# Self-attention batch by batch on array tiles, with normalised probabilities turned

### What does this kernel compute?

```python
def attention(x, w_qkv, b_qkv, w_o, b_o):
    B, T, D = x.shape
    dh = D // N_HEADS
    qkv = x @ w_qkv + b_qkv
    q, k, v = jnp.split(qkv, 3, axis=-1)
    q = q.reshape(B, T, N_HEADS, dh)
    k = k.reshape(B, T, N_HEADS, dh)
    v = v.reshape(B, T, N_HEADS, dh)
    scores = jnp.einsum('bqhd,bkhd->bhqk', q, k) / jnp.sqrt(jnp.float32(dh)).astype(x.dtype)
    probs = jax.nn.softmax(scores, axis=-1)
    ctx = jnp.einsum('bhqk,bkhd->bqhd', probs, v).reshape(B, T, D)
    return ctx @ w_o + b_o
...
h = x + attention(layer_norm(x, ln1_w, ln1_b), w_qkv, b_qkv, w_o, b_o)
return h + moe_ff(layer_norm(h, ln2_w, ln2_b), w_gate, w1, b1, w2, b2)
```

### What was edited?

Each tile of two batches now has its scores made batch by batch. The array is split into tiles of 32 rows (four heads' features) by 64 columns (the 56 queries of one batch and 8 more), so that the two batches land on partitions 0 to 63 and 64 to 127 of four banks, each with 56 keys for each head; no mask product is left. Maxima, shift and exponential run on 128 partitions by 896 elements in one instruction each. The sum is taken by VectorE from the exponentials, and they are multiplied by its reciprocal (by GpSimd for the first three tiles, by VectorE for the last) before they are turned, in eight turns of 112 columns for each tile. V is projected once for each batch, its keys twice under each other, and a mask zeroes the other head of each pair. The values are products of 16 columns by 56, on four column tiles, and come out already turned; ScalarE copies them out with the bias of V, and the output projection uses two spread weight matrices. Lines of the code before are cut from the larger parts of the diff, since they are printed above.

```diff
@@ -337,10 +333,11 @@
         x = sb("x", [T, NT, D], F32)
         y = sb("y", [T, NT, D], F32)
         z = sb("z", [T, NT, D], F32)
-        v_self = sb("v_self", [T, NT, H, DH + 1], F32)
+        v_self = sb("v_self", [T, NT, D], F32)
         hbuf = sb("hbuf", [T, NT, D], F32)
         yT = sb("yT", [P, TOK], F32)
-        qnf = sb("qnf", [P, TOK], F32)
+        qnf_more = sb("qnf_more", [P, TOK + 8], F32)
+        qnf = qnf_more[:, 0:TOK]
         qn16 = sb("qn16", [P, TOK], F16)
         st = sb("st", [T, NT, 6], F32)
         mv = sb("mv", [T, NT, 2], F32)
@@ -457,6 +454,11 @@
         mixed = (big0[0:T, :, :].rearrange("p a c -> p (a c)")[:, 0:E2 * HD2], weights[0:T, 4096:5120])
         mixed_t = ((o_all[:, 0, :], o_all[:, 1, :]), (yT[:, :], qnf[:, :]))
         s_buf = big0[0:T, 3, :]
+        self_e = [probs[:, t % N_PROBS, :] for t in range(NT)]
+        self_t = [b[0:T, :, :].rearrange("p a c -> p (a c)")[:, 0:8 * P].rearrange("p (a c) -> p a c", c=P) for b in (big1, big2)]
+        self_y = big2[:, 0:2, :].rearrange("p a c -> p (a c)")
+        self_v = [(z, v_self)[b // 4][:, b % 4, :] for b in range(B)]
+        O_BANKS = (4, 7)
         hbuf_T = spare
         qkv = big1[0:T, :, :].rearrange("p a c -> p (a c)")[:, 0:768].rearrange("p (t c) -> p t c", t=NT)
         N_FILLS, N_LATE_FILLS = 5, 2
@@ -646,13 +648,16 @@
                 elif kind == "self":
                     after(pool, "dve", ph, "k")
                     for t in range(NT):
-                        for c in range(4):
-                            if t:
-                                after(pool, "pe", ph, f"s{t - 1}_{c}")
-                            nc.gpsimd.tensor_tensor(big3[:, c, :].rearrange("p (h k) -> p h k", h=4),
-                                                    spare[:, t * T:(t + 1) * T].unsqueeze(1).broadcast_to([P, 4, T]),
-                                                    cst[:, C_BM + 4 * c:C_BM + 4 * c + 4].unsqueeze(2).broadcast_to([P, 4, T]),
-                                                    ALU.mult).then_inc(pool_step, 1)
+                        nc.gpsimd.tensor_tensor(big3[:, t, :].rearrange("p (b h k) -> p b h k", b=2, h=HQ),
+                                                spare[:, t * T:(t + 1) * T].rearrange("p (b k) -> p b k", b=2).unsqueeze(2)
+                                                .broadcast_to([P, 2, HQ, S]),
+                                                cst[:, C_M4:C_M4 + HQ].unsqueeze(1).unsqueeze(3).broadcast_to([P, 2, HQ, S]),
+                                                ALU.mult).then_inc(pool_step, 1)
+                    for t in range(NT - 1):
+                        after(pool, "dve", ph, f"recip{t}")
+                        e = self_e[t].rearrange("p (h k) -> p h k", k=S)
+                        nc.gpsimd.tensor_tensor(e, e, sumh[:, 3, :].unsqueeze(2).broadcast_to([P, H, S]), ALU.mult)\
+                            .then_inc(pool_step, 1)
                 elif kind == "q":
                     def low_parts(part):
@@ -1012,51 +1017,60 @@
                 elif kind == "self":
                     pe.wait_ge(const_in, 16 * N_CONST)
                     after(pe, "act", prior(ph, "turn"), "copied")
...
+                    mm(ps[:, 7, 0:TOK], fw[:, D:2 * D], yT[:, :], start=True, stop=True).then_inc(pe_step, 1)
+                    mm(ps[:, 4, 0:TOK], fw[:, 0:D], yT[:, :], start=True, stop=True).then_inc(pe_step, 1)
+                    after(pe, "act", ph, "doubled")
+                    for b in range(B):
+                        last = mm(ps[0:T, 5 + b // 4, (b % 4) * D:(b % 4 + 1) * D], self_y[:, b * T:(b + 1) * T], fw[:, 2 * D:3 * D], start=True, stop=True)
+                    last.then_inc(pe_step, 1)
+
+                    def self_scores(t):
+
+                        after(pe, "pool", ph, f"kb{t}")
+                        after(pe, "dve", ph, f"shift{t - 1}" if t else "q")
+                        for quad in range(QUADS):
+                            r = slice(32 * quad, 32 * quad + 32)
+                            for half in range(2):
+                                b = 2 * t + half
+                                last = mm(ps[64 * half:64 * half + 64, quad, 0:224], qnf_more[r, b * S:b * S + 64],
+                                          big3[r, t, half * 224:(half + 1) * 224], start=True, stop=True)
+                        last.then_inc(pe_step, 1)
+
+                    def self_turn(t):
+
+                        after(pe, *(("pool", ph, f"mult{t}") if t + 1 < NT else ("dve", ph, f"mult{t}")))
+                        after(pe, *(("act", ph, f"pt{t - 1}") if t else ("dve", ph, "v")))
+                        for p in range(8):
+                            last = nc.tensor.transpose(ps[0:T, 5 + p // 4, (p % 4) * P:(p % 4 + 1) * P],
+                                                       self_e[t][:, p * T:(p + 1) * T], ident)
+                        last.then_inc(pe_step, 1)
+
+                    def self_values(t):
+
+                        after(pe, "act", ph, f"pt{t}")
+                        if t >= 2:
+                            after(pe, "act", ph, f"oc{t - 2}")
+                        for half in range(2):
+                            for p in range(8):
+                                r, j = divmod(p, 4)
+                                last = mm(ps[32 * j:32 * j + 16, O_BANKS[t % 2], r * T + half * S:r * T + (half + 1) * S],
+                                          self_v[2 * t + half][:, p * 16:(p + 1) * 16],
+                                          self_t[t % 2][:, p, 64 * half:64 * half + S], start=True, stop=True)
+                        last.then_inc(pe_step, 1)
+
+                    for t in range(NT - 1):
+                        self_scores(t)
                     for t in range(NT):
...
+                        self_turn(t)
+                        if t == 0:
+                            self_scores(NT - 1)
+                        self_values(t)
                     for t in range(NT):
...
+                        after(pe, "act", ph, f"oc{t}")
+                        for r in range(2):
+                            last = mm(ps[0:T, t, 0:D], o_all[:, r, t * T:(t + 1) * T], fw[:, (3 + r) * D:(4 + r) * D],
+                                      start=r == 0, stop=r == 1)
                         last.then_inc(pe_step, 1)
...
                 elif kind == "gated":
                     gated_pe(pe, ph)
 
@@ -1181,18 +1195,26 @@
                             after(act, "pe", ph, "w_turned")
                             A(spare[0:E, :], ps[0:E, 6, 0:TOK], ACT.Copy).then_inc(act_step, 1)
                 elif kind == "self":
+                    def self_exp(t):
+
+                        after(act, "dve", ph, f"shift{t}")
+                        A(self_e[t], self_e[t], ACT.Exp).then_inc(act_step, 1)
+
+                    after(act, "act", prior(ph, "turn"), "copied")
+                    A(self_y.rearrange("p (b v s) -> p b v s", v=2, s=S),
+                      yT.rearrange("p (b s) -> p b s", s=S).unsqueeze(2).broadcast_to([P, B, 2, S]), ACT.Copy).then_inc(act_step, 1)
+                    for t in range(NT - 1):
+                        self_exp(t)
                     for t in range(NT):
...
+                        if t == 1:
+                            self_exp(NT - 1)
+                        after(act, "pe", ph, f"t{t}")
+                        A(self_t[t % 2], ps[0:T, 5:7, :].rearrange("p a (b c) -> p (a b) c", c=P), ACT.Copy).then_inc(act_step, 1)
+                        after(act, "pe", ph, f"o{t}")
+                        for r in range(2):
+                            last = A(o_all[:, r, t * T:(t + 1) * T], ps[:, O_BANKS[t % 2], r * T:(r + 1) * T], ACT.Identity,
+                                     bias=fb[:, 6 + r:7 + r])
+                        last.then_inc(act_step, 1)
                 elif kind == "gated":
                     A(sm[:, 0, 0:E2], rows[:, R_RB2, E:E + E2], ACT.Exp, scale=-1.0).then_inc(act_step, 1)
                     after(act, "dve", ph, "shift")
@@ -1219,40 +1241,47 @@
             def self_dve(dve, ph):
                 V = nc.vector
                 TT, TS, STT = V.tensor_tensor, V.tensor_scalar, V.scalar_tensor_tensor
...
+                after(dve, "pe", ph, "k")
+                TS(spare[:, :], ps[:, 7, 0:TOK], fb[:, 1:2], None, ALU.add).then_inc(dve_step, 1)
+                after(dve, "pe", ph, "q")
                 TS(qnf[:, :], ps[:, 4, 0:TOK], fb[:, 0:1], float(DH) ** -0.5, ALU.add, ALU.mult).then_inc(dve_step, 1)
...
                 after(dve, "pe", ph, "v")
...
+                for k in range(2):
+                    last = TT((z, v_self)[k][:, :, :].rearrange("p b (h d) -> p (b h) d", d=16),
+                              ps[0:T, 5 + k, :].rearrange("p (a d) -> p a d", d=16),
+                              cst[0:T, C_PM:C_PM + 16].unsqueeze(1).broadcast_to([T, 32, 16]), ALU.mult)
+                last.then_inc(dve_step, 1)
```

(89 more changed lines are left out.)

### Where does the old version spend its time?

The page is one execution under the profiler, slowest core; times in us unless marked ns, Lnnn a source line. Parts: engine busy times, 40 slices in busy tenths (PEclk is TensorE's granted clock), DMA queues, the critical chain, the costliest instruction groups (busy, mean ns, idle before and its releaser), DMA issues.

```text
span 1169.0 us, 46352 instructions
## 1 busy us (share of the span) xinstructions
PE 1076.0 (92%) x20610; PEld 745.6 (64%) x20610; DVE 721.9 (62%) x1851; ACT 634.0 (54%) x852; POOL 228.5 (20%) x189
## 2 busy tenths in 40 slices
PE   6899999799998999999998799999989899999898
PEld 2477677467774566666676356666655567778677
DVE  7778775363227877775313677778568678777222
ACT  3577667232425667667431366766721367777542
POOL 5621110040003111212001622342000131220000
PEclk9899999887999999999998899999989999999999
DMA  5533335600132476677622237767520213341011
GB/s 183 155 86 99 101 85 133 154 1 1 58 105 55 91 174 147 144 168 167 148 73 106 57 69 171 171 143 168 141 70 1 68 37 98 94 103 43 3 55 45
DMA packets 45747, 115.94 MB, mean 99 GB/s; under 512 B 11039, under 2 KB 15100, under 8 KB 45420
## 3 DMA queue, kind: packets, MB, share of 16 engines
q1 hardware_dynamic: 45548, 112.98, 38.1%
HBM read 46.56 MB, written 0.23 MB: 40 GB/s over the span
## 4 chain that ended last, share of the span: by engine, by line
PE 73%; DVE 12%; issue 8%; ACT 3%; POOL 3%; POOLq 0%; DVEq 0%; ACTq 0%
PE ps L721 32%; PE ps L878 11%; PE ps L992 7%; PE ps L861 6%; PE ps L976 6%; DVE mx_part L1394 3%; PE ps L713 2%; DVE klo L1373 2%; PE ps L1048 1%; PE ps L1025 1%; PE ps L839 1%; DVE masked_scores L1390 1%; PE ps L947 1%; DVE y L1581 1%; DVE big L1324 1%
## 5 line engine op out<-in xcount | busy, mean ns | idle before, releaser
L1098 ACT ACTIVATE probs<-ps 125x896 f32<-125x896 f32 x384 | 349.4, 917 | 190.3 <-PE ps L861 100.5
L721 PE MATMUL ps<-khi,qn 128*32 128x500 f16 (+1 forms) x2880 | 278.6, 379 | 23.0 <-DVE mx_part L1394 5.9
L1390 DVE CUSTOM_DVE_ANT_0 masked_scores<-ps,mask_q 112x500 bf16<-112x500 f32 x384 | 243.8, 673 | 88.0 <-PE ps L721 81.4
L878 PE MATMUL ps<-probs,v_aug 125*18 125x112 f32 x6144 | 278.5, 260 | 2.1 <-issue 1.3
L1394 DVE TENSOR_REDUCE mx_part<-ps 128x1 f32<-128x500 f32 x336 | 210.6, 670 | 72.5 <-PE ps L721 72.1
L878 PEld LDWEIGHTS ps<-probs,v_aug 125*18 125x18 f32 x6144 | 171.4, 98 | 90.9 <-issue 57.3
L721 PEld LDWEIGHTS ps<-khi,qn 128*32 128x32 f16 (+1 forms) x2880 | 81.8, 94 | 62.1 <-issue 16.4
L721 PE MATMUL ps<-qb,kq 97*32 97x224 f16 x3072 | 115.4, 260 | 4.9 <-issue 4.8
L861 PEld LDWEIGHTS ps<-qb,kq 125*128 125x128 f16 x1536 | 79.9, 98 | 56.3 <-issue 45.0
L861 PE MATMUL ps<-qb,kq 125*128 125x112 f16 x1536 | 110.5, 215 | 2.0 <-ACT qb L1090 1.5
L721 PE MATMUL ps<-ctxT,kvw 128*32 128x500 f32 (+1 forms) x776 | 102.0, 602 | 7.9 <-DMA xb<-in_xb 7.9
(11 more groups left out here) (244 smaller groups left out, 1128.1 us busy)
## 6 DMA issues: line engine op xcount, KB each, us to landing
ctxT<-in_ctxT SPq DMA_DIRECT2D x32, 750.0 KB, 6.8
kq<-khi SPq DMA_DIRECT2D x128, 187.5 KB, 4.0
weights<-in_moe SPq DMA_DIRECT2D x24, 512.0 KB, 3.8
kq<-khi SPq DMA_DIRECT2D x128, 93.8 KB, 2.4
kq<-klo SPq DMA_DIRECT2D x64, 187.5 KB, 4.3
kq<-mask_q SPq DMA_DIRECT2D x32, 328.1 KB
kq<-klo SPq DMA_DIRECT2D x64, 93.8 KB, 2.4
xw<-in_xw SPq DMA_DIRECT2D x4, 448.0 KB, 4.8
```

The costliest lines, as they stand in the source:

```text
L721: last = mm(out_[m:m + n], weights_[:, m:m + n], moving, start=start, stop=stop)
L878: last = mm(ps[32 * j:32 * j + VW, BANK_PV, r * T:(r + 1) * T], v_aug[0:KK, g % 2, kt, t8, :], probs[0:KK, n % N_PROBS, t8 * T:(t8 + 1) * ...
L1098: A(probs[0:KK, n % N_PROBS, :].rearrange("p (a c) -> p a c", a=2), ps[0:KK, 2 * k:2 * k + 2, 0:448], ACT.Exp).then_inc(exp_done, 1)
L1390: V.tensor_tensor_reduce(out=masked_scores[:, i % 2, :], in0=ps[0:w, bk, 0:KP], in1=mask_q[:, g % 2, k * KP:(k + 1) * KP], scale=1.0, scal ...
```

### How long did it take before?

| | |
|---|---|
| median of 3 runs | 1172.38 us (1168.92 to 1172.7) |
| the profiled execution's own time | 1170.78 us |
| its span | 1169.0 us |
| mean granted TensorE clock | 0.971 |
| TensorE busy | 1076.0 us (92%) |
| VectorE busy | 721.9 us (62%) |
| ScalarE busy | 634.0 us (54%) |
| GpSimd busy | 228.5 us (20%) |
| chain that ended last, share of TensorE | 73% |

### What was expected?

TensorE was taken to bound the self-attention stage. Projections 7.5, softmax steps 8.5, rounds 21 and copy-out 2 made 39 us in place of 52.9, a gain of 14: forecast 1158 us, 1151 to 1167 in 8 of 10 cases.

### Faster or slower?

The edit saved 1.3% of the run time.

The changed kernel took 1154.25 us (median of 4 runs, 1150.54 to 1161.87) against 1170.65 us for the kernel before (4 runs, 1168.7 to 1172.7). The ratio is 0.9866, with a 95% interval of 0.9828 to 0.9905. The profiled execution was the slowest of the four: 1161.87 us, span 1160.1 us.

A forecast was written before the change was run, and what follows sets the result against it.

The forecast's parts named there:

- TensorE bounds it: Self-attention stage before the change: TensorE is busy for 50.2 of 52.9 us, while VectorE and ScalarE have slack.
- A chain of waits sets the end: Self-attention stage after the change: TensorE's sum falls below 30 us, and serial waits set the stage's end, 39 us.
- The first turn: Start of the first turn of probabilities in the self-attention stage, put near 16 us after projections, maximum, shift, sum and multiply.
- an 896-wide VectorE pass: VectorE pass in the self-attention softmax, put at about 1.1 us from 617 ns for a 448-wide one.
- The four rounds of turn, copy and values: After the first turn, hardly overlapping: 4 us each at full clock, 6 at half, about 21 with the last scores.
- the value step: Value products within each of the four rounds, put at 1.5 to 2.6 us.
- 45 ns an instruction: Cost taken from the cross-attention's 6,144 similar instructions in 278.5 us, giving about 6 us at full clock, 10 at half.
- Copy-out and output projection: End of the self-attention stage, after the four rounds, put at 2 us together.
- The gain is 14; about 20 if the clock stays up, 10 if it stays at half: Self-attention stage: 39 us in place of 52.9, with the gain in us depending on TensorE's clock.
- The strongest way to the other side: Score products: 32-row tiles run in series, about 20 us instead of 4; about 1177 us at half clock; slower given 0.04.

### Why was the prediction right?

The main cause is TensorE's own work in the products. The kernel before was bound by TensorE in this stage (busy 53.35 of 58.13 us). The change took its scores, mask products included, from 18.8 us of busy time to 3.8 and its values from 16.6 to 3.5. With the value products alone put back in their old shape (112-column weights, 16 columns moving) the kernel took 1175.46 us, and the stage was 19.9 us longer: the whole gain is gone. With the scores alone put back it took 1166.7 us, and the stage was 8.1 us longer. With both it took 1181.21 us, 25.3 us in the stage. The rest of the change costs 7.8 us: 65.91 us with both old shapes against 58.13, at about the same TensorE work. In that run TensorE waited 6.3 us for VectorE's shift of a whole tile, and in the kernel before, which went bank by bank, its products waited for none. What remains, 25.3 less 7.8, is the 17.5 us that the stage lost, and the median fell by 16.4 us, from 1170.65 to 1154.25, inside the forecast range of 1151 to 1167 and 3.75 below the forecast of 1158.

Point by point:

- "TensorE bounds it" held. Leaving the mask products out of the kernel before took 3.6 us off TensorE and 3.5 off the stage.
- "A chain of waits sets the end" after the change held. TensorE is busy for 24.99 of 40.59 us; the stage repeated at 40.60 us with a different granted clock (0.63 against 0.66).
- The first turn was put near 16 us; it came at 15.6. The step within it, an 896-wide VectorE pass from a 448-wide one, was put at 1.1 us and measured 1.09.
- The four rounds of turn, copy and values were mis-sized. They were put at 21 us in all, with 4 us a round at full clock and 6 at half. They took 16.3, and a round at half clock took 3.95, of which turn, copy and values are 1.96, 1.02 and 0.95: that they hardly overlap held. The term that was off is the value step, put at 1.5 to 2.6 us: it measured 0.70 at a mix of clocks and 0.95 at half, and 0.59 at full clock in the kernel with the old scores put back. The forecast had taken 45 ns an instruction from the cross-attention, whose products stream 112 columns; these stream 56, and 32 of them at 0.95 us are 30 ns each.
- Copy-out and output projection were put at 2 us and took 3.8. The forecast had named the doubled projection but not priced it: 8 of these instructions took 2.05 us in the kernel before and 16 now took 3.76, both at half clock. This gave back a part of the miss above.
- "The gain is 14; about 20 if the clock stays up, 10 if it stays at half": the clock was at half for most of the rounds, and the gain was 17.5. The dependence on the clock was too strong. Between the two levels turn and values differ by 1.2 us a round (1.96 and 0.95 us, against 1.09 and 0.59), where the forecast had 2. And the early rounds are set by other engines: the second took 4.66 us with its turn at the upper level, and 4.91 us in the kernel with the old scores put back, with turn and values both at the upper level, since its copy stood behind the last tile's exponential and the next turn behind GpSimd's multiply. The forecast did not have this wait.
- The strongest way to the other side, narrow tiles that run one after another, did not come about: in the first tile, at full clock, 16 score instructions of 347 to 399 ns each took 0.63 us together. In the kernel before, two full-height instructions of 448 columns took 0.75 us of the chain, so 16 of 224 in a row would take about 3 us (an estimate). The Trainium skill describes this on the page TensorEngine Tiling (Array Packing), section Key Properties: different tiles may load weights and multiply in parallel. The trace agrees.
- What the forecast did not name is that the rest of the change costs something by itself. It lies in the forecast's 16 us to the first turn and in rounds that hardly overlap, but no term was held against the overlap of the order before. TensorE's idle time in the stage rose from 4.8 to 15.6 us, of which 6.6 is waiting for VectorE's shift ahead of the scores and 4.7 waiting for copies. That is why 28.4 us less TensorE work gave only 17.5.

### What carries over to other kernels?

When products with few moving columns load wide weights, turn them round, so that the narrow operand is the weight and the products go to separate column tiles: here a step of 32 instructions went from 3.2 to 6.2 us, by the clock, down to 0.6 to 0.95, and in the changed order it stands in series with turn and copy. Then size the serial chain that is left, and not the busy time removed, because 28.4 us less TensorE work gave 17.5 us. Measure such a change by the length of its stage between two fixed marks; it repeated within 0.01 us in two traces, while the time of the whole kernel ran from 1150.5 to 1161.9.

### What did the runs show of the hardware?

A busy TensorE did not always have the upper clock. With the old value shape the clock stayed at its lower level (1.2 GHz, 0.50) from 247.6 to 282.4 us while TensorE was busy for 31.5 of these 34.8 us, most of them in value steps that load 112 columns of weights and stream 16 behind each. With the old score shape, TensorE was busy for 12.9 of 16.8 us and the clock was at its upper level throughout. The traces do not show the reason. The windows view of the kernel with the old scores, and behind it the kernel before with a value step at the lower level:

```profile
240.20:257.00 16.80, 12.88 (x49) 6.50 (x53) 6.86 (x8) 3.65 (x4) 3.38 (x2) 1.00 0.00 1
```

```profile
271.94:277.95 6.01, 6.00 (x34) 5.91 (x32) 0.00 (x0) 0.58 (x2) 0.00 (x0) 0.50 0.00 0
```

A VectorE addition slowed down beside GpSimd. The same 512-wide addition with both operands in SBUF took 681 ns before, with GpSimd idle, and 1194 ns after, when GpSimd's last key product ran until 237.53 us. Its group before, and the timeline of the changed kernel:

```profile
L1253 DVE TENSOR_TENSOR y<-y,rows 112x512 f32<-112x512 f32 x1 | 0.7, 681 | 0.0
```

```profile
234.81 2.72 POOL L651 TENSOR_TENSOR weights<-spare,cst 128x448 f32<-128x448 f32 x3
```

```profile
236.28 0.68 DVE L1250 TENSOR_TENSOR v_self<-ps,cst 112x512 f32<-112x512 f32 x1
236.88 1.19 DVE L1254 TENSOR_TENSOR y<-y,rows 112x512 f32<-112x512 f32 x1
```

The product one line above, which reads one operand from PSUM, ran beside GpSimd at 0.68 us. The addition was 0.51 us longer with 0.65 us of overlap; with both old shapes the overlap was 0.28 us and it took 0.83. In all six traces of kernels with the new order it ended 0.54 to 0.56 us after GpSimd's last key product, whenever it had begun. The Trainium skill describes this on the page SBUF — State Buffer, section SBUF: two separate sides: a VectorE operation with two SBUF inputs and a GpSimd operation that reads SBUF lock each other out. The trace agrees. In the changed kernel the first scores were ready by 236.2 us and the addition stands just ahead of the first maximum, so by the timeline these 0.5 us lie on the path of the stage.
